# A four-layer graph network on one core: another order in node layer 1, a second turn buffer in node layers 2 and 3, half of the row-number scatters in edge layer 0, one comparison a step

## The diff under test

- Preparation scatters the row numbers of the first 49 steps only. The others go, two indirect DMAs a step, behind the four gathers of each step of edge layer 0 (`LateFirstEdges`), with their indices and numbers copied into small tiles by SyncE.
- The gathered rows of edge layers 0, 1 and 2 have four buffers and not two.
- The comparison matrix of a step is made by one `tensor_tensor` over 512 elements and not by four `tensor_scalar` over 128, in all edge layers.
- In node layer 1 the stages have another order and other lags on TensorE, ScalarE and VectorE, and the product `f` is made in two halves with the turn of `h` between them.
- In node layers 2 and 3 the turn has two buffers (PSUM and SBUF), and the turn of a step stands ahead of the product of the step before.
- In node layer 2 three of the four activations that make `x3` become `tensor_scalar` of VectorE.

```diff
-    batch = next(k for k in (7, 4, 2, 1) if T % (2 * k) == 0)
+    early = T // 2
+    batch = next(k for k in (7, 4, 2, 1) if early % k == 0 and early // k > 4)
...
-            rolled(pool, T // batch, [(first_edges, 0)])
+            rolled(pool, early // batch, [(first_edges, 0)])
             for p in range(2):
-                pool.wait_ge(sig[f"first_stored{p}"], 16 * batch * SUB * (T // batch // 2))
+                pool.wait_ge(sig[f"first_stored{p}"], 16 * batch * SUB * len(range(p, early // batch, 2)))
...
-        self.rows_in = [[sb(f"e_g{k}_{p}", [P, SUB, row_width]) for p in range(2)] for k in range(len(tables))]
+        self.rows_in = [[sb(f"e_g{k}_{p}", [P, SUB, row_width]) for p in range(depth)] for k in range(len(tables))]
...
-        sig, p = self.sig, p4 % 2
-
-        reach_gate(pool, sig[self.rows_read], t - 1, sig["pool_gate"])
+        sig, p = self.sig, p4 % self.depth
+        reach_gate(pool, sig[self.rows_read], t - self.depth + 1, sig["pool_gate"])
...
-        for j in range(SUB):
-            ins = dve.tensor_scalar(self.sel[p][:, j, :], self.drow[p][:, 1 + j * P:1 + (j + 1) * P],
-                                    pr.dst_f[:, bass.ds(t * SUB + j, 1)], None, ALU.is_equal)
-        ins.then_inc(sig["sel_made"], 1)
+        dve.tensor_tensor(self.sel[p][:, :, :], self.drow[p][:, 1:1 + STEP].rearrange("p (j e) -> p j e", j=SUB),
+                          pr.dst_f[:, bass.ds(t * SUB, SUB)].unsqueeze(2).to_broadcast([P, SUB, P]), ALU.is_equal).then_inc(
+            sig["sel_made"], 1)
...
+class LateFirstEdges:
+    def __init__(self, pr, ctx, sig):
+        nc = pr.nc
+        self.pr, self.sig = pr, sig
+        for p in range(4):
+            n = f"first_stored{p}"
+            sig[n] = pr.lasting.enter_context(nc.semaphore(f"{pr.name}_{n}"))
+            sig.kept.append(n)
+        self.idx, self.rows = ([ctx.enter_context(nc.sbuf_tensor(f"{pr.name}_first_{n}{p}", [P, 2], I32)) for p in range(4)]
+                               for n in ("idx", "rows"))
+    def load(self, sp, t, p):
+        pr, sig = self.pr, self.sig
+        reach(sp, sig[f"first_stored{p}"], dma_count(t - 4, p, 32, 4))
+        index = pr.index[:, bass.ds((t - p) * (3 * SUB // 2) + pr.T // 2 * (3 * SUB) + p // 2 * (3 * SUB) + SUB + 2 * (p % 2), 2)]
+        sp.dma_start(self.idx[p][:, :], index).then_inc(sig[f"first_loaded{p}"], 16)
+        sp.dma_start(self.rows[p][:, :], pr.row_ids[:, bass.ds(t * 2 + pr.T // 2 * SUB, 2)]).then_inc(sig[f"first_loaded{p}"], 16)
+    def store(self, pool, t, p):
+        pr, sig = self.pr, self.sig
+        reach_gate(pool, sig[f"first_loaded{p}"], dma_count(t, p, 32, 4), sig["pool_gate"])
+        for k in range(2):
+            pool.indirect_dma_start(
+                out=pr.first, out_offset=bass.IndirectOffsetOnAxis(ap=self.idx[p][:, k:k + 1], axis=0),
+                in_=self.rows[p][:, k:k + 1], in_offset=None, bounds_check=pr.T * STEP - 1, oob_is_err=False,
+            ).then_inc(sig[f"first_stored{p}"], 16)
+    def all_stored(self, pool):
+        for p in range(4):
+            pool.wait_ge(self.sig[f"first_stored{p}"], 32 * len(range(p, self.pr.T, 4)))
...
-        ec = EdgeCommon(pr, ctx, sig, [(pr.table_a, 0)], into, "messages", D + 2 * NV, banks=1)
+        ec = EdgeCommon(pr, ctx, sig, [(pr.table_a, 0)], into, "messages", D + 2 * NV, banks=1, depth=4)
+        late = LateFirstEdges(pr, ctx, sig) if with_first else None
...
-            rolled(sp, T, [(lambda t, p: ec.load_index(sp, t, p), 0), (lambda t, p: load(t, p % 2), 1),
+            firsts = [(lambda t, p: late.load(sp, t, p), 0)] if late else []
+            rolled(sp, T, firsts + [(lambda t, p: ec.load_index(sp, t, p), 0), (lambda t, p: load(t, p % 2), 1),
...
-            rolled(pool, T, [(lambda t, p: ec.gather(pool, t, p), 0)], 4)
+            firsts = [(lambda t, p: late.store(pool, t, p), 0)] if late else []
+            rolled(pool, T, [(lambda t, p: ec.gather(pool, t, p), 0)] + firsts, 4)
+            if late:
+                late.all_stored(pool)
...
-        ec = EdgeCommon(pr, ctx, sig, [(pr.table_x, 0)], pr.sums[1], "products")
+        ec = EdgeCommon(pr, ctx, sig, [(pr.table_x, 0)], pr.sums[1], "products", depth=4)
...
-        self.ps = ctx.enter_context(nc.psum_tensor(f"{pr.name}_{name}_ps", [P, 2, SUB, P], F32))
-        self.wide = ctx.enter_context(nc.sbuf_tensor(f"{pr.name}_{name}_wide", [P, SUB, P], F32))
-        self.last = ctx.enter_context(nc.sbuf_tensor(f"{pr.name}_{name}_last", [P, SUB, P], F32))
-
-    def turn(self, pe, t, rows, end=D):
-
+        self.pr, self.sig, self.name, self.deep = pr, sig, name, deep
+        self.ps = [ctx.enter_context(nc.psum_tensor(f"{pr.name}_{name}_ps{p}", [P, 2, SUB, P], F32)) for p in range(deep)]
+        self.wide, self.last = ([ctx.enter_context(nc.sbuf_tensor(f"{pr.name}_{name}_{n}{p}", [P, SUB, P], F32)) for p in range(deep)]
+                                for n in ("wide", "last"))
...
-            def product_f(t, p):
+                x_turn.turn(pe, t, p, x2[p])
+            def product_f(t, p, tiles):
                 reach(pe, sig["x_turn_taken"], t + 1)
-                for j in range(SUB):
+                for j in tiles:
                     reach(pe, sig["f_taken"], SUB * t + j - 1)
-                    x_turn.tile(pe, j, f_ps[:, j % 2, 0:2 * D], w, D, 2).then_inc(sig["f_product"], 1)
-
-            rolled(pe, T, [(turn_h, 0), (product_f, 3), (product_y, 0), (turn_x, 2)], 4)
+                    x_turn.tile(pe, p, j, f_ps[:, j % 2, 0:2 * D], w, D, 2).then_inc(sig["f_product"], 1)
+            rolled(pe, T, [(lambda t, p: product_f(t, p, (0, 1)), 3), (turn_h, 0), (lambda t, p: product_f(t, p, (2, 3)), 3),
+                           (turn_x, 2), (product_y, 0)], 4)
...
-            rolled(act, T, [(normalise, 2), (lambda t, p: h_turn.take(act, t, "y", t), 0), (take_f, 3),
-                            (lambda t, p: norm.root(act, t, p), 1), (lambda t, p: x_turn.take(act, t, "f_product", SUB * t), 2)], 4)
+            rolled(act, T, [(lambda t, p: take_f(t, p, (0, 1)), 3), (lambda t, p: h_turn.take(act, t, p, "y", t), 0),
+                            (lambda t, p: take_f(t, p, (2, 3)), 3), (lambda t, p: norm.root(act, t, p), 1),
+                            (lambda t, p: x_turn.take(act, t, p, "f_product", SUB * t), 2), (normalise, 1)], 4)
...
-            rolled(dve, T, [(add, 0), (base, 5), (lambda t, p: norm.make_bias(dve, t, p), 2), (residual, 1)], 4)
+            rolled(dve, T, [(residual, 1), (add, 0), (lambda t, p: norm.make_bias(dve, t, p), 1), (base, 4)], 4)
...
-        turn = Turn(pr, ctx, sig, "turn")
+        turn = Turn(pr, ctx, sig, "turn", 2)
...
-                reach_gate(pe, sig["turn_taken"], t, sig["pe_gate"])
-                turn.turn(pe, t, hat[p % 2], 192)
-
-            rolled(pe, T, [(product, 4), (turn_hat, 3)], 4)
+                reach_gate(pe, sig["turn_taken"], t - 1, sig["pe_gate"])
+                turn.turn(pe, t, p, hat[p % 2], 192)
+            rolled(pe, T, [(turn_hat, 3), (product, 4)], 4)
...
-                for j in range(SUB):
-                    ins = act.activation(x3[q][:, j, :], z[p][:, j, :], ACT.Identity, bias=bias[q][:, 0, j:j + 1],
-                                         scale=scale[q][:, 0, j:j + 1])
-                ins.then_inc(sig["x3"], 1)
+                act.activation(x3[q][:, 0, :], z[p][:, 0, :], ACT.Identity, bias=bias[q][:, 0, 0:1],
+                               scale=scale[q][:, 0, 0:1]).then_inc(sig["x3"], 1)
...
-            rolled(act, T, [(root, 2), (make_hat, 3), (take_f, 4), (lambda t, p: turn.take(act, t, "f", 2 * t), 3), (make_x3, 3)], 4)
+            rolled(act, T, [(root, 2), (make_hat, 3), (lambda t, p: turn.take(act, t, p, "f", 2 * t - 2), 3), (take_f, 4), (make_x3, 3)], 4)
...
+            def rest_of_x3(t, p):
+                q = p % 2
+                reach(dve, sig[f"x3_stored{q}"], dma_count(t - 2, q, 16))
+                reach(dve, sig["bias"], t + 1)
+                for j in range(1, SUB):
+                    ins = dve.tensor_scalar(x3[q][:, j, :], z[p][:, j, :], scale[q][:, 0, j:j + 1], bias[q][:, 0, j:j + 1],
+                                            ALU.mult, ALU.add)
+                ins.then_inc(sig["x3_rest"], 1)
...
-            rolled(dve, T, [(step, 0, 2)], 4)
+            rolled(dve, T, [(step, 0, 2), (rest_of_x3, 3)], 4)
...
-                reach_gate(pe, sig["turn_taken"], t, sig["pe_gate"])
-                turn.turn(pe, t, att[p % 2])
-
-            rolled(pe, T, [(product, 1), (turn_att, 0)], 4)
+                reach_gate(pe, sig["turn_taken"], t - 1, sig["pe_gate"])
+                turn.turn(pe, t, p, att[p % 2])
+            rolled(pe, T, [(turn_att, 0), (product, 1)], 4)
...
-            rolled(act, T, [(lambda t, p: norm.root(act, t, p), 2), (lambda t, p: turn.take(act, t, "y", t), 0), (normalise, 3)], 4)
```

(52 more changed lines are left out.)

31 lines of the change are left out of this document (15 added, 16 removed).

## The program it belongs to

```python
x = _layernorm(x + layer0(x, node_vec1, src, dst, edge_attr_4, edge_attr_64, ...))
x = _layernorm(x + layer1(x, edge_index, edge_attr_4, edge_attr_16, ...))
x = _layernorm(x + layer2(x, node_vec1, edge_attr_16, edge_attr_4, src, dst, ...))
x = _layernorm(x + layer3(x, edge_attr_16, edge_attr_4, ..., edge_index))
# layer0, the edge part (layer2 is of the same kind, without the cross product):
w = silu(edge_scalars @ fc_w1) @ fc_w2
m = tensor_product(h[edge_src], edge_attr, w)
agg = segment_sum(m, edge_dst)
# layer1, the node part, with what layer2 reads:
h = x + agg;  y = (hs @ L_s, hv @ L_v);  x = _layernorm(x + y)
f = (x @ Wl1, x @ Wsc) * node_attr
# layer3: attention with a softmax over the edges of a destination
```

## Where the time went without the edit

| what | value |
|---|---|
| time, median of 3 runs | 7539.46 us (7527.52 to 7551.96) |
| the profiled execution's own time, and its span | 7544.61 us, 7542.8 us |
| busy share of the span | TensorE 74%, weight load 67%, VectorE 71%, ScalarE 50%, GpSimd 53% |
| mean DMA rate | 135 GB/s |

### Its profile

One profiled execution on the slowest core, in us unless ns is written; L12 is line 12 of the kernel. 1 busy time (PEld: TensorE's weight loads), 2 busy tenths in 40 slices (PEclk: granted clock), 3 DMA queues, 4 the chain that ended last, 5 costly groups with the idle time before them and its releaser, 6 DMA issues. The chain is left out here.

```text
span 7542.8 us, 148009 instructions
## 1 busy us (share of the span) xinstructions
PE 5546.8 (74%) x35088; PEld 5052.1 (67%) x35088; DVE 5334.5 (71%) x19238; ACT 3737.7 (50%) x9415; POOL 3997.5 (53%) x4011
## 2 busy tenths in 40 slices
PE   3449999544588777777999466658888888887777
PEld 3337888444488667776888455557777777776776
DVE  1117888699777644544777566659999999996666
ACT  0004555588655456665555599943333333333444
POOL 6765555576566554444556455544444444443665
PEclk6559999755699989999999788878888888887665
DMA  6764455588655455554555577732222222222555
GB/s 127 119 114 128 140 141 142 154 234 232 181 163 161 130 144 151 149 152 123 150 148 150 142 221 223 222 102 66 68 68 68 69 69 66 68 68 75 162 161 153
DMA packets 811668, 1019.31 MB, mean 135 GB/s; under 512 B 232759, under 2 KB 517048, under 8 KB 811470
## 3 DMA queue, kind: packets, MB, share of 16 engines
q1 hardware_dynamic: 614062, 688.53, 32.2%
q0 software_dynamic: 183424, 297.90, 16.7%
q10 hardware_dynamic: 14112, 32.12, 1.4%
HBM read 623.47 MB, written 394.59 MB: 135 GB/s over the span
## 5 line engine op out<-in xcount | busy, mean ns | idle before, releaser
L494 POOL DMA_INDIRECT n_s_rows<-sums,n_s_idx x1568 | 1566.0, 999 | 1159.4 <-DMA n_s_idx<-first 750.2
L381 POOL DMA_INDIRECT l_e_g<-table_a,l_e_gidx x1176 | 1211.3, 1030 | 1511.0 <-DVE l_rows L1915 585.1
L1849 ACT ACTIVATE l_turned<-l_turn_ps 128x384 f32<-128x384 f32 x784 | 371.3, 490 | 932.7 <-PE l_turn_ps L1768 926.2
L429 ACT ACTIVATE l_e_out<-l_e_sums 128x192 f32<-128x192 f32 (+3 forms) x1568 | 488.1, 311 | 331.9 <-PE l_e_sums L421 137.8
L681 PEld LDWEIGHTS l_m_ps<-l_w,l_turned 128*128 128x128 f32 x3920 | 521.5, 191 | 57.8 <-ACT l_turned L729 55.1
L681 PE MATMUL l_m_ps<-l_w,l_turned 128*128 128x96 f32 (+2 forms) x3920 | 553.3, 272 | 5.6
L1768 PE MATMUL l_turn_ps<-ident,l_tp_msg 128*128 128x128 f32 x2352 | 433.6, 310 | 133.5 <-DVE l_tp_msg L547 111.9
L729 ACT ACTIVATE l_turned<-l_turn_ps 128x384 f32<-128x384 f32 (+1 forms) x784 | 321.7, 435 | 408.4 <-PE l_turn_ps L674 408.3
L381 POOL DMA_INDIRECT l_e_g<-table_x,l_e_gidx x392 | 389.6, 994 | 190.2 <-issue 110.9
L1101 PE MATMUL n_acc_a<-n_w,n_xa 128*128 128x160 f32 x784 | 227.8, 467 | 331.2 <-DMA n_xb<-in_xT_narrow 326.9
L381 POOL DMA_INDIRECT l_e_g<-table_c,l_e_gidx x392 | 400.3, 1021 | 129.4 <-issue 129.4
(11 more groups left out here) (264 smaller groups left out, 18188.7 us busy)
## 6 DMA issues: line engine op xcount, KB each, us to landing
l_e_drow<-in_dst_rows SPq DMA_DIRECT2D x392, 257.0 KB, 3.7
table_x<-n_x SPq DMA_DIRECT2D x196, 320.0 KB
n_x<-table_x SPq DMA_DIRECT2D x196, 320.0 KB, 4.1
table_a<-n_f SPq DMA_DIRECT2D x196, 320.0 KB
sums<-l_e_out SPq DMA_DIRECT2D x98, 384.0 KB, 4.5
sums<-l_e_out SPq DMA_DIRECT2D x98, 328.0 KB
sums<-l_e_out SPq DMA_DIRECT2D x98, 324.0 KB, 4.2
table_a<-p_h ACTq DMA_DIRECT2D x98, 320.0 KB
```

The lines of the kernel that those rows point to most:

```text
L381: pool.indirect_dma_start(out=self.rows_in[k][p][:, j, 0:D], out_offset=None, in_=table, in_offset=bass.IndirectOffsetOnAxis(ap=self.gathe ...
L429: act.activation(self.out[p][:, j, 0:self.width], self.o_ps[k % 2][:, 0:self.width], ACT.Copy).then_inc(self.sig["out_ready"], 1)
L494: pool.indirect_dma_start(out=self.rows[p][:, j, :], out_offset=None, in_=self.sums, in_offset=bass.IndirectOffsetOnAxis(ap=self.idx[p][:, ...
L1849: act.activation(turned[k % 2][:, :], turn_ps[k % 2][:, 0:3 * P], ACT.Copy).then_inc(sig["turn_taken"], 1)
```

## On the chip

The edit cost 10.0% of the run time.

The changed kernel takes 8296.8 us (median of 4 runs, 8289.99 to 8303.56) against 7542.1 us before: a ratio of 1.1002, 95% interval 1.0981 to 1.1024. It is 755 us slower. The profiled execution has a span of 8299.2 us.

The account below looks back on a forecast made before the run. Nine passes run in a row with barriers, each with its own limit, so savings add: 75 + 120 + 65 + 65 + 30 + 15 - 5 = 365 us less, 7175 us; predicted 7190 us, range 7060 to 7320.

Parts of the forecast that it names:

- Node layer 3: Node layer 3: second turn buffer removes TensorE's wait for ScalarE, four gathers hold GpSimd 5.1 us; 5.5 us a step, 65 us less.
- Node layer 2: Node layer 2, bound by ScalarE: three 0.51 us activations go to VectorE, DMA is next; 6.75 us a step, 65 us less.
- Node layer 1: Node layer 1: 8.6 us a step, partly mutual waiting; the new order removes much of it, 7.4 us, saving 120 us.
- Edge layer 0: Edge layer 0: TensorE always busy, six transfers take 7.7 us of a step of 8 us; 5 us added.
- Preparation: Preparation: with half of the scatters gone, the 48 steps left after 290 us take 3.9 us each, 75 us less.
- Edge layer 3: Edge layer 3, bound by VectorE: one 0.68 us comparison for four of 0.28; 43 us over 98 steps, 30 counted.
- Edge layer 1: Edge layer 1: deeper gathers give perhaps 15 us.
- The way to slower: Scatters make GpSimd limit edge layer 0 at 9 us a step (+100 us), node-layer waits only move; near 7580 us; slower 0.03.

## Review

### Why the prediction was wrong

Forecast were 7190 us (a sum of 365 us less, 7175); measured were 8297 us, 755 us more. The main cause is the order of stages on an engine that runs them strictly as listed. In node layers 2 and 3 the change puts the turn of a step (the transposes of its rows) ahead of the product of the step before on TensorE. The turn needs what another engine makes in this step, and that engine has work in front of it that waits for the product. So the product no longer runs under the other engine's work, and the two take turns: 9.89 us a step for 6.14 in node layer 3, 10.03 for 7.30 in node layer 2. With TensorE's order alone put back the kernel fell from 8297 to 7635 us; with that order alone put into the kernel before, that one rose from 7525 to 8356 us. Node layer 1 has the same fault on VectorE: the residual of the step before, which waits for TensorE's last product, stands ahead of the sum `h` that TensorE turns next. With the sum ahead of the residual again, and the rest of that layer's new order kept, its step went from 10.26 to 5.74 us.

The step of the prediction that failed is the same in three terms: it credited waits of node layers 1, 2 and 3 as gains (120, 65 and 65 us) without following the loop that the new order makes. These passes lost 165, 264 and 365 us. With four orders put back (TensorE's in node layers 2 and 3, ScalarE's copies in node layer 2, `add` ahead of `residual` in node layer 1, and the small loads behind the edge features in edge layer 0) and all else of the change kept, the kernel took 7055 us for 7525 of the kernel before beside it. That this is near the forecast is in part luck: against the kernel before, preparation gained 144 us for a forecast of 75, node layer 1 273 for 120 and node layer 2 105 for 65, while node layer 3 gained 7 for 65 and edge layer 0 lost 90 for 5.

- *Node layer 3, forecast at 5.5 us a step with a second turn buffer.* Wrong. The forecast took the busy times of the engines as the new limit and did not follow the loop that the new order makes: turn, product (5.2 us), residual, statistics, attention (4.4 us), and the turn again. Nor did the buffer take TensorE's wait for ScalarE's copies away: with the old order it stayed at 1.27 us a step, and the layer at 6.11 us for 6.14. Whether a longer lag between turn and product would use the second buffer was not tried.
- *Node layer 2, forecast at 6.75 us because ScalarE gives three activations to VectorE.* The relief was of about the forecast size: ScalarE's busy time fell from 6.8 to 5.6 us a step in the kernel that took 6.22 us, 1.2 us for a forecast of 1.5. The time of the step in the change as made was not. With the product first on TensorE alone it took 7.20 us; with ScalarE's copies in the old order too, 6.22 us. In the change as made, ScalarE's 2.9 us of `n_hat`, the normalised rows, TensorE's turn and its product come one after the other.
- *Node layer 1, forecast at 7.4 us, since the new order would take much of the waiting away.* This had no mechanism behind it but the busy times, and came out at 10.26 us. With `add`, which makes `h`, ahead of `residual` on VectorE, and everything else of the new order kept, the layer took 5.74 us. That is less than the 6.7 us for which the forecast read TensorE as busy. That reading was taken at a granted clock of 0.93, and at 1.00 the same products need less time.
- *Edge layer 0, forecast to lose 5 us.* It lost 131 us. The forecast counted six transfers of GpSimd at 7.7 us of a step of 8 and took TensorE to stay busy. The 7.7 us were right. What it put at nothing was the waiting for transfers: GpSimd waited another 1.5 us a step for row indices, and TensorE 0.9 us for edge features. The scatters make the other transfers take longer. In a kernel with the small loads issued behind the edge features the layer took 8.79 us a step. Without the late scatters that kernel took 7.88 there, and its DMA share was 0.52 and not 0.70; SyncE's transfers held the DMA engines for 2.8 us a step and not 4.2, for the same bytes. Without the small loads it took 8.65, which is not clear of noise. Whether GpSimd's instructions or the slower transfers set the loss stays open. So what preparation wins by handing over half of the scatters (142 us, forecast 75), edge layer 0 gives back nearly in full (131 us).
- *Preparation, forecast at 3.9 us for each step left once half of the scatters are gone.* The direction was right, the size was not: after the last scatter the other 49 steps took 2.7 us each. From 250 to 375 us the DMA rate was 219 GB/s at a share of 0.80, where it was 122 GB/s at 0.71 under the scatters.
- *Edge layer 3, forecast to gain 30 us from one comparison for four.* It gained 15. The one comparison took 0.683 us, as estimated (0.68). The four it replaces do not take 4 x 0.28 us: their row has 340.5 us busy for 392 steps' worth, 0.87 us each, since such instructions overlap. The gain is 0.19 us a step, not 0.44, and 98 steps of it are 18 us.
- *Edge layer 1, forecast to gain 15 us from deeper gathers.* It gained 15 (10 against a second execution of the old code); the comparison and the deeper gather were not told apart, so the match may be luck.
- *The way to slower* named waits that only move, and GpSimd as the limit of edge layer 0, and gave 7580 us. For edge layer 0 it came near (9.21 us a step for its 9), though with the forecast's own 7.7 us of GpSimd and waits on top. For the node layers it assumed that a reordered chain can at worst gain nothing. A reordering can make a chain longer than any that was there.

### What to carry to other kernels

- When stages are reordered, write for each engine the list with its waits and follow one loop around: for each stage, what it needs of this step, and who waits for the stage behind it. A stage that waits for this step's data must not stand ahead of one whose input is ready and on whose output that very data depends. A second buffer did not help against that here.
- Busy times per step say little about the time that a new order gives. TensorE's are not even a lower bound when they were read below full clock: node layer 1 went to 5.74 us a step where 6.6 to 6.7 had been read. Before a wait is credited as a gain, find the loop that holds it, and cost the loop that the new order makes.
- A count times a mean duration overstates a group of short instructions that overlap; divide the busy time of the group. And moving tiny transfers "under" a busy pass is not free because the engine that issues them fits: here the DMA engines were busy for half of the time only, and the other transfers of the pass still took about half as long again.

### What the runs showed of the hardware

- Scattered 4-byte writes to HBM cost much more DMA time than their bytes suggest, most of it in the transfers beside them. Two scatters a step (256 numbers of 4 bytes) raised the DMA share of edge layer 0 from 0.52 to 0.70. At 7.88 and 8.79 us a step that is 4.10 and 6.15 us of all 16 engines, 2.05 us more for 1 KB, where the layer moved over 1 MB a step. About 0.65 us of it stands on the queue of GpSimd's transfers, and 1.4 us on that of SyncE's, which moved the same bytes.
- The 256 pieces of 8 bytes a step from SBUF to SBUF showed no cost clear of noise: without them the layer took 8.65 us for 8.79, and with them but without the scatters 7.88 us, where the kernel before, which has neither, took 7.86. The Trainium skill, "DMA: Bandwidth & Descriptors", section "Why small descriptors are slow (HBM only)", says that transfers within SBUF do not suffer the penalty of small descriptors. The runs agree with it.
- TensorE's granted clock fell where the overlap was broken. In node layer 3 it was 0.53 with the turn first, and 0.61 with the product first. In node layer 1 it was 0.84 in the changed kernel with TensorE busy for 89 of 125 us, and 1.00 (2.4 GHz) with `add` ahead of `residual` again, where TensorE was busy throughout. There it cost time too: the same products kept TensorE busy for 7.3 us a step at 0.84 and for 5.74 us, the whole step, at 1.00. In node layer 3 no such cost shows: the product of one step took 3.5 us with the turn first and 3.6 us in the kernel before. The Trainium skill, "TensorE: Matmul & The Clock Gate", section "Part 1: The HAM clock gate (the "warmup" mystery)", calls the slow clock the default state that activity releases. The trace agrees.
- Gathers took longer when many of them read one and the same row of HBM. With half of the row numbers missing, node layer 0 took 7.14 us a step for 5.87, at a DMA share of 0.93 and 192 GB/s, against 0.85 and 234 GB/s with all of them (the kernel of 7055 us). The queue of the gathers held the 16 engines for 3.5 us a step and not 1.6, for the same bytes. This was a side effect of a run made for something else, and was not followed up.
